# Gate logits from raw rows, and a reordered expert plan, in a two-attention and mixture-of-experts kernel

## The diff under test

- The gate's transposes read the raw rows `z` and wait for `yb_read`, no longer for `norm`. The copies to `h2T` carry no gain; `ln2` is multiplied into `w_gate` once, at the start. The row scale `sc[:, 1, :]` is applied where VectorE reads the logits from PSUM. `norm` is still computed and stored for the experts. The load of the next `z` waits for the copies of the transposes.
- In the plan, indices are turned to bfloat16 first, and the compares read bfloat16. Both `tile_hot` tables are written first (second choice, then first), then the product of the first choice with the token's tile number is done by VectorE, and then both `slot_hot` tables. GpSimd does the second choice's product alone. ScalarE takes the choices in reversed order.

```diff
+                wait(sp, tb_t, b * NC)
                 sp.dma_start(x1, x1_d[b]).then_inc(xz_in, 16)
                 sp.dma_start(z, z_d[b]).then_inc(xz_in, 16)
...
             def h2T_0(b):
                 wait(act, gate_done, b)
-                transposed(tb_t_ps, tb_t, h2T, ln2, 0)(b)
+                transposed(tb_t_ps, tb_t, h2T, None, 0)(b)
...
-                "end_b": {4: h2T_0, 5: transposed(tb_t_ps, tb_t, h2T, ln2, 1)},
+                "end_b": {4: h2T_0, 5: transposed(tb_t_ps, tb_t, h2T, None, 1)},
...
+                for c in range(NC):
+                    ins = nc.vector.tensor_scalar(w_gate[:, c, :], w_gate[:, c, :], ln2[:, c:c + 1], None, ALU.mult)
+                ins.then_inc(gate_scaled, 1)
...
                 wait(dve, gate_ps, b + 1)
-                nc.vector.tensor_copy(lg[:], side[:, 0:NT * E].rearrange("p (t e) -> p t e", t=NT)).then_inc(gate_read, 1)
+                wait(dve, tb_rstd, b + 1)
+                nc.vector.tensor_tensor(lg[:], side[:, 0:NT * E].rearrange("p (t e) -> p t e", t=NT),
+                                        sc[:, 1, :].unsqueeze(2).to_broadcast([P, NT, E]), ALU.mult).then_inc(gate_read, 1)
...
-            def transposes(norm_ready, ps, read, c):
+            def transposes(rows, ready, per, ps, read, c):
                 def f(b):
                     if c == 0:
-                        wait(pe, norm_ready, b + 1)
+                        wait(pe, ready, (b + 1) * per)
...
-                        ins = nc.tensor.transpose(bank[:, t * P:(t + 1) * P], norm[:, t, c * P:(c + 1) * P], ident[:])
+                        ins = nc.tensor.transpose(bank[:, t * P:(t + 1) * P], rows[:, t, c * P:(c + 1) * P], ident[:])
...
             def router(b):
+                wait(pe, gate_scaled, 1)
                 wait(pe, tb_t, (b + 1) * NC)
...
-                          4: transposes(tb_norm, tb_t_ps, tb_t, 0), 5: transposes(tb_norm, tb_t_ps, tb_t, 1)},
+                          4: transposes(z, yb_read, 2, tb_t_ps, tb_t, 0), 5: transposes(z, yb_read, 2, tb_t_ps, tb_t, 1)},
...
-            for c in range(CHOICES):
-                n = slice(c * ALL_NT, (c + 1) * ALL_NT)
-                pool.wait_ge(tile_hot_done, c + 1)
-                nc.gpsimd.tensor_tensor(tile_data[:, n, 0, :], tile_hot[:, n, :],
-                                        told_tile[:].unsqueeze(2).to_broadcast(wide_tiles),
-                                        ALU.mult).then_inc(tile_told, 1)
+            n = slice(ALL_NT, 2 * ALL_NT)
+            pool.wait_ge(tile_hot_done, 1)
+            nc.gpsimd.tensor_tensor(tile_data[:, n, 0, :], tile_hot[:, n, :],
+                                    told_tile[:].unsqueeze(2).to_broadcast(wide_tiles), ALU.mult).then_inc(tile_told, 1)
...
-                    pe.wait_ge(tile_told, n // ALL_NT + 1)
-                    pe.wait_ge(place_told, n // ALL_NT + 1)
+                    pe.wait_ge((first_told, tile_told)[n // ALL_NT], 1)
+                    pe.wait_ge(place_told, CHOICES)
                     pe.wait_ge(hot_done, n // ALL_NT + 1)
...
             nc.vector.tensor_copy(told_tile[:], tile_of_token).then_inc(told_done, 1)
+            nc.vector.tensor_copy(slot_no_bf[:], slot_no)
+            nc.vector.tensor_copy(tile_no_bf[:], tile_no).then_inc(told_done, 1)
...
-            link(nc.vector.tensor_tensor(pick[:, tile, :], pick[:, tile, :], pick[:, q, :], ALU.add))
+            nc.vector.tensor_copy(pick_bf[:, 1, :], pick[:, slot, :])
+            link(nc.vector.tensor_tensor(pick_bf[:, 0, :], pick[:, tile, :], pick[:, q, :], ALU.add))
+            dve.wait_ge(told_done, 2)
...
-            for c in range(CHOICES):
-                n = slice(c * ALL_NT, (c + 1) * ALL_NT)
-                nc.vector.tensor_tensor(tile_hot[:, n, :], pick[:, tile, n].unsqueeze(2).to_broadcast(wide_tiles),
-                                        tile_no.unsqueeze(1).to_broadcast(wide_tiles), ALU.is_equal).then_inc(tile_hot_done, 1)
-                nc.vector.tensor_tensor(slot_hot[:, n, :], pick[:, slot, n].unsqueeze(2).to_broadcast(wide_slots),
-                                        slot_no.unsqueeze(1).to_broadcast(wide_slots), ALU.is_equal).then_inc(hot_done, 1)
+            of_choice = [slice(c * ALL_NT, (c + 1) * ALL_NT) for c in range(CHOICES)]
+            for n in reversed(of_choice):
+                nc.vector.tensor_tensor(tile_hot[:, n, :], pick_bf[:, 0, n].unsqueeze(2).to_broadcast(wide_tiles),
+                                        tile_no_bf[:].unsqueeze(1).to_broadcast(wide_tiles),
+                                        ALU.is_equal).then_inc(tile_hot_done, 1)
+            dve.wait_ge(tile_hot_done, 2)
+            nc.vector.tensor_tensor(tile_data[:, of_choice[0], 0, :], tile_hot[:, of_choice[0], :],
+                                    told_tile[:].unsqueeze(2).to_broadcast(wide_tiles), ALU.mult).then_inc(first_told, 1)
+            for n in of_choice:
+                nc.vector.tensor_tensor(slot_hot[:, n, :], pick_bf[:, 1, n].unsqueeze(2).to_broadcast(wide_slots),
+                                        slot_no_bf[:].unsqueeze(1).to_broadcast(wide_slots), ALU.is_equal).then_inc(hot_done, 1)
```

More of the change, by code:

```diff
@@ L254, in attention_phase @@
                                                                    sem("gate_e_done"), sem("gate_done"))
-        gate_read, router_dve = sem("gate_read"), sem("router_dve")
+        gate_read, router_dve, gate_scaled = sem("gate_read"), sem("router_dve"), sem("gate_scaled")
         base_spilled, normed_spilled = sem("base_spilled"), sem("normed_spilled")
@@ L1260, in _ @@
                 "fold_queries": {0: fold_queries}, "fold_rest": {0: fold_rest}, "gates": {0: gates},
-                "prep_a": {3: transposes(pa_norm, pa_t_ps, pa_t, 0), 4: transposes(pa_norm, pa_t_ps, pa_t, 1),
+                "prep_a": {3: transposes(norm, pa_norm, 1, pa_t_ps, pa_t, 0), 4: transposes(norm, pa_norm, 1, pa_t_ps, pa_t, 1),
                            5: qa_project(0), 6: qa_project(1)},
                 "end_a": {0: end_project(0, wo_a, ya_ps, x1_done, 0), 1: end_project(0, wo_a, ya_ps, x1_done, 1),
-                          4: transposes(ta_norm, ta_t_ps, ta_t, 0), 5: transposes(ta_norm, ta_t_ps, ta_t, 1)},
+                          4: transposes(norm, ta_norm, 1, ta_t_ps, ta_t, 0), 5: transposes(norm, ta_norm, 1, ta_t_ps, ta_t, 1)},
                 "prep_b": {2 * i: b_project(i) for i in range(3)} | {6: b_values},
                 "end_b": {0: end_project(B, wo_b, yb_ps, yb_read, 0), 1: end_project(B, wo_b, yb_ps, yb_read, 1),
-                          4: transposes(tb_norm, tb_t_ps, tb_t, 0), 5: transposes(tb_norm, tb_t_ps, tb_t, 1)},
+                          4: transposes(z, yb_read, 2, tb_t_ps, tb_t, 0), 5: transposes(z, yb_read, 2, tb_t_ps, tb_t, 1)},
                 "router": {0: router}})
@@ L1302, in expert_phase @@
         told_tile = sb("told_tile", [P, ALL_NT], BF16)
+        slot_no_bf = sb("slot_no_bf", [P, P], BF16)
+        tile_no_bf = sb("tile_no_bf", [P, EXPERT_TILES], BF16)
+        pick_bf = sb("pick_bf", [P, 2, PICKS], BF16)
         slot_hot = sb("slot_hot", [P, PICKS, P], BF16)
@@ L1340, in expert_phase @@
         y_ps, y_done, rows_o_done, added = sem("y_ps"), sem("y_done"), sem("rows_o_done"), sem("added")
-        pool_passed = sem("pool_passed")
+        pool_passed, first_told = sem("pool_passed"), sem("first_told")
         block = ctx.enter_context(nc.Block())
@@ L1471, in _ @@
         def _(act):
-            for c in range(CHOICES):
+            for c in reversed(range(CHOICES)):
                 n = slice(c * ALL_NT, (c + 1) * ALL_NT)
-                act.wait_ge(tile_hot_done, c + 1)
+                act.wait_ge(tile_hot_done, CHOICES - c)
                 nc.scalar.activation(tile_data[:, n, 1, :], tile_hot[:, n, :], ACT.Copy,
```

## What the kernel has to compute

```python
x = x + tanh(g_xattn) * xattn(ctx, ctx, layernorm(x))           # stage A
# stage B, on layernorm(x), batch by batch
x = x + attn @ wo.T                                             # z in the kernel
h = x * rsqrt(mean(x * x) + EPS) * ln2_w                        # rmsnorm
logits = h @ gate_w.T                                           # (2048, 8)
topw, topi = top_k(softmax(logits), 2); topw /= sum(topw)
out = sum over e of (silu(h @ w1[e].T) * (h @ w3[e].T)) @ w2[e].T * wfull[:, e]
return x + out
```

## Baseline

| what | us |
|---|---|
| median of 3 executions | 838.62 |
| their range | 838.04 to 842.15 |
| the profiled execution, its own time | 837.1 |
| its span in the trace | 835.3 |
| first phase (attention, gate), until | 578.98 |
| plan, until the first slots are read at | 595.11 |
| first up projection of the expert loop at | 603.05 |

### Profiler output for the unedited kernel

One profiled execution on the slowest core, in us unless ns is written; L12 is line 12 of the kernel. 1 busy time (PEld: TensorE's weight loads), 2 busy tenths in 40 slices (PEclk: granted clock), 3 DMA queues, 4 the chain that ended last, 5 costly groups with the idle time before them and its releaser, 6 DMA issues. The chain is left out here.

```text
span 835.3 us, 13783 instructions
## 1 busy us (share of the span) xinstructions
PE 693.8 (83%) x4664; PEld 416.4 (50%) x4665; DVE 506.6 (61%) x950; ACT 419.2 (50%) x836; POOL 274.9 (33%) x362
## 2 busy tenths in 40 slices
PE   0466999789989989989898988773299999999992
PEld 0211222323323324545454544433299999999992
DVE  2356798499899888778776874634533333333330
ACT  1223878366666666656565664520344444444430
POOL 3333344122322312324211100201535555555542
PEclk9856999899999999989999998965599999999996
DMA  8799347512812512515755512511022223332321
GB/s 148 217 299 287 114 139 205 151 51 58 239 53 62 154 52 58 159 52 186 206 155 174 175 56 74 177 51 51 20 40 45 47 49 51 48 48 45 51 38 19
DMA packets 48284, 89.88 MB, mean 108 GB/s; under 512 B 9207, under 2 KB 33787, under 8 KB 47071
## 3 DMA queue, kind: packets, MB, share of 16 engines
q1 hardware_dynamic: 34346, 63.66, 26.6%
q0 software_dynamic: 10944, 22.97, 13.0%
q10 hardware_dynamic: 2948, 2.66, 1.2%
HBM read 54.86 MB, written 34.15 MB: 107 GB/s over the span
## 5 line engine op out<-in xcount | busy, mean ns | idle before, releaser
L770 ACT ACTIVATE probs<-score_k 128x512 f32<-128x512 f32 (+3 forms) x512 | 245.7, 512 | 176.1 <-PE score_k L1233 90.6
L1046 DVE TENSOR_REDUCE neg_max<-score_q 128x2 f32<-128x1024 f32 (+3 forms) x256 | 256.2, 1015 | 81.6 <-PE score_q L1216 46.0
L1229 PE MATMUL score_k<-w 99*128 99x512 bf16 (+3 forms) x384 | 139.4, 363 | 23.2 <-DMA w<-max_rows 18.8
L1213 PE MATMUL score_q<-w 97*128 97x512 bf16 (+3 forms) x384 | 141.4, 375 | 10.2 <-DVE neg_max L1046 9.7
L1455 PE MATMUL up<-h_t,up_weights 128*128 128x128 f32 x1248 | 147.7, 277 | 0.0
L1455 PEld LDWEIGHTS up<-h_t,up_weights 128*128 128x128 f32 x1248 | 144.6, 194 | 0.1
L1213 PEld LDWEIGHTS score_q<-w 97*128 97x128 bf16 x384 | 37.7, 100 | 115.3 <-DVE neg_max L1046 63.2
L1574 DVE TENSOR_TENSOR g_t<-up,silu 128x512 f32<-128x512 f32 x39 | 27.0, 691 | 102.8 <-ACT silu L1492 102.8
L1486 ACT ACTIVATE up_weights<-w 128x2048 f32 x39 | 74.4, 1911 | 14.7 <-issue 10.1
L1492 ACT ACTIVATE silu<-up 128x512 f32<-128x512 f32 x39 | 23.3, 597 | 112.2 <-PE up L1455 112.2
L1399 POOL DMA_INDIRECT out<-y,rows_o x39 | 62.6, 1604 | 49.2 <-DVE y L1580 48.3
(11 more groups left out here) (188 smaller groups left out, 820.5 us busy)
## 6 DMA issues: line engine op xcount, KB each, us to landing
w<-in_w POOLq DMA_DIRECT2D x24, 512.0 KB, 4.7
w<-ka_d SPq DMA_DIRECT2D x3, 1536.0 KB, 10.0
w<-qa_d SPq DMA_DIRECT2D x3, 1536.0 KB, 11.6
x<-in_x SPq DMA_DIRECT2D x8, 512.0 KB, 6.8
ka_d<-w SPq DMA_DIRECT2D x4, 768.0 KB, 3.7
qa_d<-w SPq DMA_DIRECT2D x8, 384.0 KB, 5.9
qb_d<-w SPq DMA_DIRECT2D x8, 384.0 KB, 3.3
w<-qb_d SPq DMA_DIRECT2D x2, 1536.0 KB
```

What stands on the lines that cost most here:

```text
L770: nc.scalar.activation(probs[:, e % PT_QUADS, i, q0:S], score_k[n % SK_BUFS][:, q0:S], ACT.Exp, scale=SCALE[is_b(cc)]).then_inc(exp_done, 1)
L1046: nc.vector.tensor_reduce(neg_max[:, h // GH, (h - 1) % GH * NT + t:h % GH * NT + t + 1:NT], score_q[pair % SQ_PAIRS][:, :, 0:width], AX.X ...
L1213: ins = nc.tensor.matmul(bank[:, 0:width], stacks(c)[0][0:ROWS_MAX, h, t * P:(t + 1) * P], stacks(c)[1][0:ROWS_MAX, kv(c, h), 0:width], st ...
L1229: ins = nc.tensor.matmul(score_k[n % SK_BUFS][:, q0:S], stacks(cc)[1][0:ROWS_EXP, kv(cc, h), kt * P:(kt + 1) * P], stacks(cc)[0][0:ROWS_EX ...
```

## On the chip

Change in run time: -1.2%.

| | us |
|---|---|
| before, median (4 runs, 838.04 to 842.15) | 839.27 |
| after, median (4 runs, 827.63 to 831.13) | 829.55 |
| ratio after to before | 0.9884, 95% interval 0.9861 to 0.9908 |
| span of the profiled execution, before and after | 835.3 and 829.3 |

The change is faster by 1.16%, 9.7 us between the medians. The profiled execution of before took 837.1 us, less than each of its four timed ones; that of after took 831.13 us, the slowest of its four.

What follows compares the result with a forecast made beforehand. Almost all change was placed where nothing runs beside the chain: after the last batch's attention and in the plan. 838.6 - 6.4 (last batch) - 0.3 (plan) + 0.1 (scaling, waits) = 832.0 us, range 829.5 to 834.6.

Steps and rivals of the forecast that it cites:

- an earlier start of the last batch's gate work on TensorE: After the last batch's attention: transposes start at 562.44 us on raw rows; 5.2 us earlier end at unchanged TensorE speed.
- The clock: Last batch's gate product: TensorE should still be at 2.4 GHz; the product took 1.90 us in mid-unit, 3.58 here.
- What ends the stretch: Last batch: gate product ends near 567, before VectorE's scaled rows; logit read starts at 567.65 instead of 574.04 us.
- The batches in the middle: In the middle of the units, transposes are hidden by other work, so nothing comes from there.
- The plan: Ahead of the experts: VectorE ends the slot tables near 593.5 and the slots come 0.3 us earlier.
- one standstill of 1.1 us: In the plan: one product fewer on GpSimd spares VectorE one wait for it, about 1.1 us.
- The forecast end, 14.5 us into the plan: In the plan: VectorE was to end the slot tables near 593.5 us on the timeline.
- bfloat16 would not speed up a compare with a broadcast element: In the plan: compares keep their present speed; if bfloat16 doubled the slot compares, another 2.2 us would go.
- The expert loop might have kept TensorE at the lower clock for longer: Expert loop starts in another phase, TensorE stays slow longer: no gain, 837 to 839 us; chance of within 0.5%: 0.10.
- VectorE held for 3.2 us in the plan: GpSimd's product holds VectorE for its whole 3.2 us: no gain, 837 to 839 us; chance of within 0.5%: 0.10.
- the gate scaling and the added waits: Gate scaling and waits added by the change: a cost of about 0.1 us.
- The term for the last batch: After the last batch's attention: logit read comes earlier through raw rows and a faster TensorE, 6.4 us gained.

## Review

### Why the prediction was right, and where its size fell short

**The main cause: an earlier start of the last batch's gate work on TensorE.** The prediction said that transposes, copies and gate product would start when the raw rows are ready instead of the scaled ones, and that this would bring the logit read 6.4 us forward. The traces show 6.50 us (12.29 us from the last sum to the logit read before, 5.79 after). With raw rows for the last batch alone the kernel was 0.73% faster (ratio 0.9927, 0.9896 to 0.9957), about 6.1 us. With the whole change but the old wait for the scaled rows in front of the transposes, the stretch was 12.22 us, and the time was not to be told from that of before (0.9984, 0.9959 to 1.0009).

**The clock.** The prediction said that TensorE would still be found at its upper level. The gate product took 1.94 us instead of 3.58, with a granted clock of 0.95 in that stretch. Where the old wait was kept, TensorE was idle for 6.03 us, the clock was 0.50, which is the 1.2 GHz level, and the product took 3.55 us. The Trainium skill, "TensorE: Matmul & The Clock Gate", Part 1 on the clock gate, describes that TensorE is slowed after idle time and full again after a spell of work; the trace agrees: the idle time ahead of the transposes was 6.03 us where they ran slowly and 0.85 us where they ran fast, and in the expert loop TensorE, busy without a gap, went from 0.50 (597.3 to 601 us) to 0.95 (601 to 603).

**What ends the stretch.** TensorE's gate product ended at 567.25, and the logit read came at 568.41, behind VectorE's scaled rows, as predicted (1.06 us after their start in this trace). Had transposes, copies and product taken their old 6.38 us (567.62 to 574.00 before), the read would have come at 563.31 + 6.38 = 569.69, 1.3 us later. By that estimate 5.2 of the 6.5 us are the earlier start and 1.3 the faster TensorE; no run here separated the two.

**The batches in the middle: the step that missed.** The prediction gave them nothing, because the transposes were taken to be hidden by other work. In the trace of before TensorE waited for the scaled rows in two of the three, 0.63 us up to 472.54 and 0.62 us up to 529.57. Both waits are gone with raw rows and stand, at 0.55 to 0.63 us, in every trace that keeps the old wait there. That is about 1.3 us of TensorE's time. How much of it reaches the total is not shown. Part of it only changes place: up to the end of attention TensorE's waits for the loads of `qb_stack` came to 11.0 to 11.3 us in the four traces with the old wait and to 11.7 to 11.8 us in the four without it. By an estimate from these rows 0.5 to 0.7 us remain (1.25 - 0.75 and 1.1 - 0.4). With raw rows for the first three batches only, the kernel took 839.5 us beside 840.38 (0.9981, 0.9951 to 1.001), which fits 1.3 us, 0 and 3.

**The plan.** The prediction said 0.3 us; the traces show 0.1 (16.09 to 15.99 us from its first sum to the slots) and with the plan's part alone 0.2 (15.87), and the time did not move (0.9999, 0.9974 to 1.0023). One step of the reasoning missed: moving a product from GpSimd to VectorE was to spare VectorE one standstill of 1.1 us ahead of its slot tables. Before, one stood there (the second tile table took 1.83 us, the first 0.81); after, one still does (VectorE's product took 1.72 us and ended 0.66 us behind GpSimd's). So VectorE's queue grew by the product and the two copies: its slot tables ended 14.61 us into the plan, 13.68 before. The forecast end, 14.5 us into the plan, was met by luck, as its own terms (13.68 - 1.1 + 0.9) give 13.5. The last placing matmuls now wait for VectorE at 14.61; GpSimd, for which they had waited, ended at 14.78. One long pole was exchanged for another nearly as long. That bfloat16 would not speed up a compare with a broadcast element held: a slot table took 2.28 us from float32, and two in a row took 4.48 from bfloat16. The Trainium skill, "Vector Engine (DVE) Microarchitecture Reference", section 5.1, reports that one 2-byte element read 16 times in a two-source operation ran at the plain rate on trn2; the trace agrees, with each element read 128 times.

**What was feared and did not come.** The expert loop might have kept TensorE at the lower clock for longer. From its first up projection to the end it took 232.3 us before and 232.0 after, and it began at a granted clock of 0.50 both times, for about 4 us (603 to 607 before, 597.3 to 601 after). Nor was VectorE held for 3.2 us in the plan: GpSimd's product itself took 1.66 us. For the gate scaling and the added waits the prediction put 0.1 us; the scaling is two VectorE instructions of 0.22 us beside attention, at 111 us, and no run shows what they cost.

**The size.** 832.0 us was forecast from a base of 838.6, and 829.55 was measured beside 839.27: 9.7 us faster against 6.7. That it fell inside the range of 829.5 to 834.6, by 0.05 us, was luck. The term for the last batch was right (6.5 against 6.4) and the plan over-sized by 0.2 us, so the sum was about 3 us short. The two waits in the middle give 0.5 to 0.7 us of these by the estimate above, so the traces account for about 7.2 us (6.5 + 0.6 + 0.1). The first comparison, 0.9884 (0.9861 to 0.9908), asks for 7.7 us at least, and a second one of the same kernels, 0.9896 (0.9856 to 0.9937), for 5.3 to 12.1 us. With raw rows for the last batch alone the kernel was 2.0 us behind the whole change (832.84 and 830.84), by medians whose intervals overlap. About 2.5 us of the 9.7 are in no row. Scatter is the likeliest reason and isn't shown to be all of it: the same kernel before took 832.39 to 843.84 us in one set, and in eight traces, of seven kernels, the end of attention lay anywhere between 554.11 and 560.03 us.

### What to carry to other kernels

Where one chain runs alone at the seam of two phases, look for a scale per row ahead of a matmul: it commutes with the product, so the matmul can start from the raw rows and the scale goes on the small result. Count both the head start and the clock that TensorE still has, but end the sum at the next engine in the row, here VectorE with its own 5.8 us. Beside full engines the same edit gave nothing that the time could show; still, before a term is put at nothing, look in every batch for idle time of the nearly full engine just ahead of the edited instruction: here two of three batches had some. And moving a job from one engine to another gains only down to the second one's new end: GpSimd ended 14.78 us into the plan, VectorE ended at 13.68 and, with the job, at 14.61.

### What the runs showed of the hardware

GpSimd's product and VectorE's two-input operations in SBUF went one after the other and not side by side. Its record was 3.14 us before and 1.66 us after, for the same 624 elements. Both ended 1.09 us after VectorE's instruction of the moment: VectorE's slot table ended at 586.47 + 2.28 = 588.75 and GpSimd at 586.70 + 3.14 = 589.84; after, 581.85 and 582.94. And VectorE's next instruction ended 0.66 us behind GpSimd both times (590.50 and 583.60), little less than it takes alone (two tile tables took 1.53 us). The pair of rows from the timeline of before:

```profile
586.47 2.28 DVE L1544 TENSOR_TENSOR slot_hot<-pick,slot_tables 128x2048 bf16<-128x2048 f32 x1
...
586.70 3.14 POOL L1379 TENSOR_TENSOR tile_data<-tile_hot,told_tile 128x624 bf16<-128x624 bf16 x1 [7.62 <-DVE tile_hot L1542]
```

So a long record of GpSimd can be mostly waiting: 2.05 of its 3.14 us passed while VectorE's table was still running. The Trainium skill, "SBUF — State Buffer", section "Who interferes with whom", calls the port pair that the two share an exclusive lock which also a VectorE operation with two SBUF inputs takes; the trace agrees, with GpSimd's last 1.09 us as VectorE's standstill each time. The same compare on VectorE with and without a product of GpSimd beside it bears it out: 1.50 us before, where GpSimd's second product ran until 593.80, and 0.47 us after, where none ran.

```profile
592.63 1.50 DVE L1547 TENSOR_TENSOR past_end<-slot_tables,end_tile 128x312 f32<-128x312 f32 x1
```
```profile
587.93 0.47 DVE L1564 TENSOR_TENSOR past_end<-slot_tables,end_tile 128x312 f32<-128x312 f32 x1
```

This is read from the starts and ends; no run took the product away altogether.

The end of attention moved by 5.9 us between traces, and the two projections of the last batch by 1.6 us (5.98 to 7.62 us from `o_norm` to the last sum), with no change in their code; the second projection ran 1.89 us in the trace of before, at a granted clock of 1.00 (559.7 to 561.7 us), and 3.17 us in that with the gate's part alone, at 0.61 (561.8 to 565.1). At a size of 6 us, single traces have to be compared by stretch, not by span.
